# Expert tiles ordered by routing position, second-layer attention placed between tiles, second-layer MLPs after them

## What was changed

The order of the tiles is now that in which routing opens them: a tile of an expert is placed by the group whose rows first reach it. So the first 2(g+1)+7 tiles hold all rows of the groups up to g. The gathers of a group start when these tiles are stored. The first-choice gather still adds into `x`; the second-choice gather writes a buffer `y2` without adding, and DVE adds it. A static plan lists 34 positions of 4 steps each: 23 tiles, the MLPs of groups 0 to 5, an empty position, MLP 6, two empty ones, MLP 7. The attention of a group is issued at fixed steps between the chunks of whatever stands there; by the plan, groups 0 to 4 start theirs before the last tile's steps end, groups 5 to 7 after. DVE's multiplication of a tile's result by the routing weight becomes one instruction in place of four. The preparation of the MLP's weights is moved to earlier tiles.

```diff
-                    nc.tensor.matmul(acc[0:EXPERTS, 128:128 + P], before[:, GB, :], ones_r[:, :], start=True, stop=True)
...
+                    nc.tensor.matmul(acc[0:OPENINGS, 128:130], flat(counts[:, 1:, :]), ones_r[:, 0:2], start=True, stop=True)
+                    nc.tensor.matmul(acc[0:OPENINGS, 130:132], flat(counts[:, 0:GROUPS, :]), ones_r[:, 0:2], start=True, stop=True)
...
+                    nc.vector.tensor_tensor(opened[:, :], tiles_at[2][:, 0:1], tiles_at[2][:, 2:3], ALU.subtract).then_inc(t_tiles, 1)
...
+def tiles_before(g):
+    return 2 * (g + 1) + EXPERTS - 1
+
+class Plan:
+    JOBS = ([("tile", j) for j in range(TILES)] + [("mlp", g) for g in range(6)] +
+            [None, ("mlp", 6), None, None, ("mlp", 7)])
...
+    GATHER_EVERY, GATHERED = 9, 8
+    def __init__(self):
...
+        for g in range(GROUPS):
+            stored = FCH * (self.AT["tile", tiles_before(g) - 1] + 1) + 4
+            self.gather[g] = max(stored, self.gather[g - 1] + self.GATHER_EVERY) if g else stored
+            self.stat[g] = self.gather[g] + self.GATHERED
+            self.norm[g] = self.stat[g] + 2
+            wide = int(g < 5)
+            self.turn[g] = self.clear_of(2, self.norm[g] + 1 + wide)
+            self.scores[g] = self.turn[g] + 1 + wide
+            self.prob[g] = self.scores[g] + 3 + wide
+            self.out[g] = self.clear_of(1, self.prob[g] + 1 + wide)
+            self.mlp_norm[g] = FCH * (self.AT["mlp", g] - 2) + 1
...
             def _(pe):
...
-                for u in range(CHUNKS_ALL):
-                    j, c = divmod(u, FCH)
-                    down(u)
-                    if u + AHEAD < CHUNKS_ALL:
-                        up(u + AHEAD)
...
-                pe.wait_ge(prepared, 1)
-                for s in range(Slot.COUNT):
...
+                for s in range(PLAN.POSITIONS):
+                    p, c = divmod(s, FCH)
+                    down(s)
+                    up(s + AHEAD)
+                    if c == 1 and PLAN.job(p - 1)[0] == "tile":
+                        back(PLAN.job(p - 1)[1])
+                    for kind, n in PLAN.turns(s):
+                        turn(kind, n, p + 2)
...
+                    for g in PLAN.groups(PLAN.scores, s):
+                        pe.wait_ge(lora_used, 2)
                         pe.wait_ge(a_xT, g + 1)
...
             def _(dve):
...
-                    for b in range(GB):
-                        op = nc.vector.tensor_scalar(yo[j % 2][:, b, :], out_ps[:, b * DIM:(b + 1) * DIM],
-                                                     xs[j % BUFS][:, b, DIM:DIM + 1], None, ALU.mult)
-                    op.then_inc(yo_ready, 1)
+                    nc.vector.tensor_tensor(yo[j % 2][:, :, :], out_ps[:, :].rearrange("p (b d) -> p b d", b=GB),
+                                            xs[j % BUFS][:, :, DIM:DIM + 1].to_broadcast([P, GB, DIM]), ALU.mult).then_inc(yo_ready, 1)
...
+                    for g in PLAN.groups(PLAN.stat, s):
                         dve.wait_ge(y_first[g], 16 * GB)
                         dve.wait_ge(y_second[g], 16 * GB)
+                        own(nc.vector.tensor_tensor(x[:, batches(g), :], x[:, batches(g), :], y2[g % 2][:, :, :], ALU.add))
                         statistics(g, a_stats, a_mv, a_var)
...
             def _(pool):
...
+                    if n == 0 and b == 0:
+                        for i in range(2):
+                            pool.wait_ge(y_stored[i], 16 * ((tiles_before(g) + 1 - i) // 2))
+                        if g > 1:
+                            pool.wait_ge(a_var, g - 1)
...
-                for s in range(Slot.COUNT):
+                for s in range(PLAN.POSITIONS):
...
+                    for g in range(GROUPS):
+                        if PLAN.gather[g] <= s < PLAN.gather[g] + GB:
+                            for i in range(2):
+                                k = 2 * (s - PLAN.gather[g]) + i
+                                gather(g, k // GB, k % GB)
```

More of the change, by code:

```diff
@@ L433, in head_attention @@
         iota8 = sb("iota8", [P, EXPERTS])
[L434 to L441, removed]
+        counts = sb("counts", [P, GROUPS + 1, EXPERTS], F32R)
+        iota_tile = sb("iota_tile", [GROUPS * EXPERTS, TILES])
+        expert_row, blank_row = sb("expert_row", [1, GROUPS * EXPERTS]), sb("blank_row", [1, TILES])
+        tiles_at = [sb(f"tiles_at{i}", [GROUPS * EXPERTS, 4]) for i in range(3)]
+        opened, place = sb("opened", [GROUPS * EXPERTS, 1]), sb("place", [GROUPS * EXPERTS, 1])
+        told = sb("told", [GROUPS * EXPERTS, 3])
+        lies_at = sb("lies_at", [GROUPS * EXPERTS, TILES])
+        row_of = sb("row_of", [1, TILES])
         turned_wq, turned_wk = sb("turned_wq", [DIM, DIM]), sb("turned_wk", [DIM, CDIM])
@@ L633, in route_ranks @@
                     nc.tensor.matmul(route_ps[:, RANKS], above_r[:, :], flat(chosen[:, :, :]), start=True, stop=False)
-                    nc.tensor.matmul(route_ps[:, RANKS], ones_r[:, :], flat(before[:, 0:GB, :]), start=False, stop=True)\
+                    nc.tensor.matmul(route_ps[:, RANKS], ones_r[:, :], flat(before[:, :, :]), start=False, stop=True)\
                       .then_inc(r_rank, 1)
@@ L680, in tail @@
                     pe.wait_ge(t_tiles, 1)
[L681 to L685, removed]
+                    nc.tensor.matmul(acc[0:OPENINGS, START], above[0:OPENINGS, 0:OPENINGS], opened[:, :],
+                                     start=True, stop=True).then_inc(t_start, 1)
+                    value_fold(2)
+                    pe.wait_ge(t_lies, 1)
+                    for i, cols in enumerate(TOLD):
+                        mm = nc.tensor.matmul(acc[0:1, cols], told[:, i:i + 1], lies_at[:, :], start=True, stop=True)
+                    mm.then_inc(t_rows, 1)
+                    for g in range(3, GROUPS):
                         value_fold(g)
@@ L979, in tile_table @@
[L979 to L988, removed]
+                    own(nc.vector.tensor_scalar(tiles_at[1][:, :], tiles_at[0][:, :], ROUND, None, ALU.add))
@@ L990, in tail @@
+                    own(nc.vector.tensor_tensor(row_of[:, :], acc[0:1, TOLD[1]], row_of[:, :], ALU.subtract))
+                    own(nc.vector.tensor_tensor(row_of[:, :], row_of[:, :], blank_row[:, :], ALU.add))
+                    nc.vector.tensor_scalar(table[:, 1, :], row_of[:, :], float(TILE), None, ALU.mult)
                 def tail():
@@ new lines, with clear_of, job, chunk @@
+class Plan:
+    JOBS = ([("tile", j) for j in range(TILES)] + [("mlp", g) for g in range(6)] +
+            [None, ("mlp", 6), None, None, ("mlp", 7)])
+    AT = {job: p for p, job in enumerate(JOBS) if job}
+    POSITIONS = FCH * len(JOBS)
+    GATHER_EVERY, GATHERED = 9, 8
+    FIRST_PREPARED, LORA = 2, {(4, 3): 0, (6, 3): 1}
+    def __init__(self):
+        self.gather, self.stat, self.norm, self.turn, self.scores, self.prob, self.out, self.mlp_norm = ({} for _ in range(8))
+        for g in range(GROUPS):
[9 more added lines that the diff above has]
+            self.mlp_norm[g] = FCH * (self.AT["mlp", g] - 2) + 1
+    def clear_of(self, c, s):
+        return s + 1 if s % FCH == c else s
+    def job(self, p):
+        return self.JOBS[p] if 0 <= p < len(self.JOBS) and self.JOBS[p] else (None, None)
+    def chunk(self, s):
+        kind, n = self.job(s // FCH)
+        return kind, n, s % FCH
+    def earlier(self, p):
+        return next((self.JOBS[q] for q in range(p - 1, -1, -1) if self.JOBS[q] and (q - p) % 2 == 0), (None, None))
+    def turns(self, s):
+        kind, n = self.job(s // FCH + 2) if s % FCH == 2 else (None, None)
+        return [(kind, n)] * (kind is not None) + [("attention", g) for g in range(GROUPS) if self.turn[g] == s]
+    def groups(self, step, s):
+        return [g for g in range(GROUPS) if step[g] == s]
@@ L1269, in batches, with high_from_dve @@
+PLAN = Plan()
+def high_from_dve(c):
+    return c in (1, 2)
 def batches(g):
@@ L1294, in rest @@
         yo = [sb(f"yo{i}", [P, GB, DIM]) for i in range(2)]
+        y2 = [sb(f"y_second{i}", [P, GB, DIM]) for i in range(2)]
         b_fc, b_row = sb("b_fc", [P, FCH]), sb("b_row", [1, GTOK])
@@ L1368, in down @@
[L1368 to L1374, removed]
-                    nc.tensor.matmul(y, hi, h[0], start=(c == 0), stop=False)
-                    nc.tensor.matmul(y, lo, h[0], start=False, stop=False)
-                    mm = nc.tensor.matmul(y, hi, h[1], start=False, stop=(c == FCH - 1))
-                    if c == FCH - 1:
-                        mm.then_inc(y_mm, 1)
+                turn_read = {"tile": x_ready, "mlp": m_xT, "attention": a_xT}
@@ new lines, in _, with turn @@
+                out_read = {"tile": yo_ready, "attention": a_added}
+                turned_last, out_last = [], []
+                def turn(kind, n, p):
+                    if turned_last:
+                        last, k = turned_last.pop()
+                        pe.wait_ge(turn_read[last], k + 1)
+                    turned_last.append((kind, n))
```

(154 more changed lines are left out.)

300 lines of the change are left out of this document (101 added, 199 removed).

## The computation

```python
# layer 0
x = x + tanh(g_xattn[0]) * L0_xattn(layernorm(x), ctx)       # 16 heads of 64, LoRA on every projection
x = x + tanh(g_ffn[0])   * L0_ffn(layernorm(x))              # router, 8 experts, top 2 of them for each token
# layer 1
x = x + tanh(g_xattn[1]) * L1_xattn(layernorm(x), ctx)       # one head of 128
x = x + tanh(g_ffn[1])   * L1_ffn(layernorm(x))              # 128 -> 512 -> 128, fake-quantized weights + LoRA

# L0_ffn, the experts
logits = x @ router_w.T
top_v, top_i = top_k(logits, 2);  rw = softmax(top_v)
h = gelu(einsum('th,efh->etf', x, w1) + b1)
y = einsum('etf,ehf->eth', h, w2) + b2
out = einsum('eth,te->th', y, combine)                       # combine holds rw at the two experts of a token
```

## The kernel as it stood

| what | value |
|---|---|
| median of three runs | 947.45 us |
| the profiled execution | 946.35 us |
| its span in the profile | 944.6 us |
| busy PE (TensorE matmul) | 785.9 us (83%) |
| busy DVE (VectorE) | 635.3 us (67%) |
| busy ACT (ScalarE) | 527.7 us (56%) |
| busy POOL (GpSimd) | 420.6 us (45%) |
| mean granted TensorE clock | 0.915 |

### Profiler output for the unedited kernel

One profiled execution on the slowest core, in us unless ns is written; L12 is line 12 of the kernel. 1 busy time (PEld: TensorE's weight loads), 2 busy tenths in 40 slices (PEclk: granted clock), 3 DMA queues, 4 the chain that ended last, 5 costly groups with the idle time before them and its releaser, 6 DMA issues. The chain is left out here.

```text
span 944.6 us, 14572 instructions
## 1 busy us (share of the span) xinstructions
PE 785.9 (83%) x4406; PEld 659.4 (70%) x4406; DVE 635.3 (67%) x1947; ACT 527.7 (56%) x950; POOL 420.6 (45%) x638
## 2 busy tenths in 40 slices
PE   5899999999989999999899883999999214766778
PEld 4679888778778787888788672778878113545665
DVE  3778888788898888888887631878888212343332
ACT  1756665666656666666566452777777102443443
POOL 0035366556565665565654740000000468777710
PEclk8979999999999999999999976999999655887779
DMA  7523023233142232422411147667675212222201
GB/s 183 152 68 115 12 93 103 68 124 85 52 129 83 98 97 65 127 77 59 133 51 47 35 117 262 215 216 253 226 248 166 50 22 31 40 36 37 37 16 34
DMA packets 51014, 95.93 MB, mean 102 GB/s; under 512 B 13828, under 2 KB 33863, under 8 KB 46055
## 3 DMA queue, kind: packets, MB, share of 16 engines
q1 hardware_dynamic: 39511, 86.88, 29.8%
q0 software_dynamic: 11264, 8.43, 5.1%
q10 hardware_dynamic: 192, 0.06, 0.0%
HBM read 73.51 MB, written 46.52 MB: 127 GB/s over the span
## 5 line engine op out<-in xcount | busy, mean ns | idle before, releaser
L1048 POOL TENSOR_TENSOR prob<-expd,inv 128x464 f32<-128x464 f32 (+1 forms) x256 | 144.7, 584 | 174.8 <-DVE inv L843 164.1
L1674 POOL DMA_INDIRECT x_sb<-slot_outputs,slot_of_token x64 | 100.2, 1565 | 163.4 <-DMA slot_outputs<-yo 145.1
L602 PEld LDWEIGHTS acc<-vals,probT 120*128 120x128 f32 x1024 | 134.1, 191 | 7.3 <-issue 0.9
L602 PE MATMUL acc<-vals,probT 120*128 120x128 f32 x1024 | 135.2, 275 | 0.7 <-issue 0.7
L765 ACT ACTIVATE vals<-val_ps 116x512 f32<-116x512 f32 x128 | 76.4, 597 | 83.4 <-PE val_ps L550 83.3
L557 PE MATMUL probT_ps<-ident,prob 128*120 128x128 f32 x512 | 80.1, 279 | 33.8 <-POOL prob L1048 32.7
L861 DVE TENSOR_TENSOR keys_lo<-key_ps,keys_hi 128x464 fp32r<-128x464 f32 x123 | 78.2, 636 | 41.7 <-ACT keys_hi L781 41.5
L787 ACT ACTIVATE expd<-shifted 128x480 f32<-128x480 f32 x128 | 77.1, 602 | 42.4 <-DVE shifted L853 42.4
L840 DVE TENSOR_REDUCE total<-expd 128x4 f32<-128x464 f32 (+1 forms) x256 | 89.8, 392 | 9.6 <-issue 5.1
L853 DVE TENSOR_TENSOR shifted<-score_ps,top 128x464 f32<-128x464 f32 (+1 forms) x256 | 92.4, 403 | 4.4
L760 ACT ACTIVATE probT<-probT_ps 120x512 f32<-120x512 f32 x128 | 76.3, 596 | 34.0 <-PE probT_ps L557 33.4
(11 more groups left out here) (326 smaller groups left out, 1884.9 us busy)
## 6 DMA issues: line engine op xcount, KB each, us to landing
w<-expert_rows SPq DMA_DIRECT2D x23, 1026.5 KB, 5.8
slot_outputs<-in_x SPq DMA_DIRECT2D x96, 211.0 KB
expert_rows<-expert_split SPq DMA_DIRECT2D x16, 512.0 KB, 3.7
xs<-slot_rows SPq DMA_DIRECT2D x23, 258.0 KB, 2.7
slot_outputs<-yo SPq DMA_DIRECT2D x23, 256.0 KB, 2.0
slot_rows<-in_x SPq DMA_DIRECT2D x15, 258.0 KB, 4.1
vals<-vipa_scratch SPq DMA_DIRECT2D x128, 8.0 KB
expert_in<-in_w1T SPq DMA_DIRECT2D x8, 256.0 KB, 2.7
```

The source lines that it names most:

```text
L602: mm = nc.tensor.matmul(acc[:, b * DIM:(b + 1) * DIM], probT[:, h * TOK:(h + 1) * TOK], vals[s % 2][:, h * DIM:(h + 1) * DIM], start=(s == ...
L1048: op = nc.gpsimd.tensor_tensor(out, part, bcast(inv[:, u % 2, seg, :], n), ALU.mult)
L1674: nc.gpsimd.indirect_dma_start(x[:, g * GB + b, :], None, ys_dram[:, :], bass.IndirectOffsetOnAxis(ap=kept.slot_of[:, g, i:i + 1], axis=0) ...
```

## Timing with the edit

Change in run time: -7.1%.

The changed kernel takes 879.13 us (median of 4 runs, 877.17 to 884.42) against 947.8 us for the kernel before (median of four runs, one more than the three of the section on the time before). The ratio is 0.9288, with a 95% interval of 0.9238 to 0.9338. That is 7.1% faster. The profiled execution took 877.17 us, its span is 875.4 us.

A forecast was written before the change was run, and what follows sets the result against it. Tiles bound by TensorE; the stretch behind them, paced by GpSimd's gather issue, becomes TensorE-bound once gathers start under the tiles. Last tile near 770 us + 76 MLPs + 15 attention + 7 fill and drain = 868 us, range 845 to 892.

The forecast's parts named there:

- 118.5 us of issue: Behind the last tile, before the change: GpSimd issuing 64 gathers, 100.2 us plus 18.3 us of issue gaps, sets the pace.
- 30 us of delay: Tile stretch: attention of five groups added at 6 us each, 30 us, so the last tile ends near 770 us.
- a small bubble: Tile stretch: part of the 6 us charged for each group's attention, beside TensorE's work; not sized separately.
- VectorE's spare time, 2.7 us in 20: Tile stretch: VectorE has 2.7 us to spare in 20, the reason given for charging 6 us per group.
- 98 us predicted: Behind the last tile: eight MLPs 76 us, attention of three groups 15, filling and draining about 7.
- the mixed clock: Behind the last tile: two main MLP matmul groups, 42.8 + 33.5 us before, priced 9.5 us per group.
- Attention and the drain: Behind the last tile: three groups' attention at 5 us each, 15 us; filling and draining the last steps, about 7 us.
- the clock's gift: Behind the last tile: the MLP at full clock may give a few microseconds back; not in the sum.
- The way to the other side: Tile stretch: in-order waits expose about 20 us per group, eight add 160 us, near 976 us; slower given 0.02.

## Review

### Why the prediction was nearly right, and which term was mis-sized

The prediction was 868 us with a range of 845 to 892; measured were 879.13 us. The direction, the main cause and the range held. Two terms were off, in opposite directions, 20 us too little and 13 us too much, so a part of the nearness is luck.

**What makes the kernel faster.** GpSimd's issue of the 64 gathers left the path. Before, it could start only behind the last tile, and TensorE was busy there for only 120.5 of 207.4 us, partly at half clock. The prediction said that this issue leaves the path once the gathers run under the tiles. That is shown: with every gather held until all tiles were stored, and attention and MLPs behind them, the kernel took 934.79 us, a ratio to the kernel before of 0.9862. With the gathers early and attention and MLPs still behind the last tile it took 875.85 us, 0.9221. The whole change has 0.9288. The remaining 1.4 points (0.9862 against 1) are there with the gathers late. One candidate is the second gather being plain (963 ns in place of 1,565 ns for 32 of them); it was not tried alone. From the first tile's result to the end TensorE's idle time fell from 87.9 to 35.6 us, and its busy time from 261.9 to 243.3 us at a clock of 0.96 in both parts.

The prediction's 118.5 us of issue are little more than half of the 205 us behind the tiles. GpSimd's rows in the kernel before show how they still set the pace:

```profile
811.17 1.66 POOL L1674 DMA_INDIRECT x_sb<-slot_outputs,slot_of_token  x1 [0.18 <-issue]
...
828.05 0.23 POOL L1680 TENSOR_SCALAR m_veps<-m_mv 128x4 f32<-128x4 f32 x1 [2.20 <-DVE m_mv L1620]
...
830.91 1.66 POOL L1674 DMA_INDIRECT x_sb<-slot_outputs,slot_of_token  x1 [0.18 <-issue]
```

A group takes 19.7 us of its queue: 14.7 for eight gathers, 2.2 of waiting for VectorE's statistics, 2.9 for two inverse roots. Eight groups take 155.4 us, and 46.1 us follow behind the last gather.

**The last tile: 30 us of delay predicted, 50 measured.** This is the step that missed. The prediction charged 6 us for each of five groups' attention, "TensorE's work and a small bubble", and nothing for the gathers under the tiles; nor did it place any MLP work there. The stretch from the first to the last tile's result grew from 142.4 to 190.8 us, by 48.4. With the gathers early and all attention put behind the last tile it was 147.6 us. So the gathers cost about 5 us. The other 43.2 us are 26.7 us more busy time of TensorE and 16.5 us more idle time. The busy time is that of attention, of some 30 matmuls of the first MLP, and of tile matmuls at a clock of 0.96 instead of 1.00. Within it the idle time is the larger surprise: 3.3 us for each of five groups, more than the small bubble that 6 us left room for. The first group alone showed waits of 2.4 and 3.1 us on TensorE, behind a 4.1 us wait of VectorE for gathered rows.

**Which engine makes the bubbles.** The prediction argued from VectorE's spare time, 2.7 us in 20. Leaving out 7.4 us of VectorE's work in the tile stretch shortened the stretch by 3.8 us; leaving out the exponential's table took 13.6 us off ScalarE there and shortened it by 4.3 us. Neither gives back what it removed, and both differences are small beside the 5 to 8 us between runs of one kernel, so neither engine's load alone is the limit. Starting the first group's statistics three steps later shortened the stretch by 11.9 us, 7.2 us of it work that moved behind the stretch and 4.7 us idle time. This points to waits in in-order queues, each of which holds back the tile work queued behind it; that these make all 16.5 us was not shown.

**Behind the last tile: 98 us predicted, 85.4 measured.** The prediction put all eight MLPs there, at the mixed clock of the kernel before: 76 us for the two main matmul groups. At a clock near full they took 68.2 us, and 8.0 us of these ran before the last tile's result was finished, so 60.2 us are left. Attention and the drain were taken as 15 and 7 us; they and the MLPs' smaller parts make the other 25.2. The prediction named the clock's gift in words and left it out of the sum.

The terms add up: 868 + 18.4 (tiles) - 12.6 (behind them) + 1.7 (the first tile's result came that much later) is 875.5, beside a span of 875.4 us. The rest to 879.13 is run-to-run spread and the difference between span and time.

**What the change did not gain.** Its largest part, attention between the tiles, gave nothing by itself. With the gathers early and all attention behind the last tile the ratio was 0.9221 (0.9188 to 0.9253), no worse than the changed kernel's 0.9288 (0.9238 to 0.9338). 43.2 us less in the tiles were 43.4 us more behind them. The prediction did not ask this question; it took the placement as given. The Trainium skill, in "Perfetto Trace Analysis", section "Optimization Strategy", says that interleaving regimes with different most-contended engines may help. The runs agree for the gathers, whose engine was idle under the tiles (0.70 us busy in 142), and not for attention in this placement, whose engines were 75 to 99% busy there.

The way to the other side, every group exposing about 20 us and a time near 976 us, did not come about: all that was added to the tiles came to 8.6 us for each of five groups, beside the 5 us of the gathers.

### What to carry to other kernels

Look first for the engine that is idle in the busy stretch and alone in the slow one, and move only its work: here GpSimd's gathers, for about 5 us of cost under the tiles. Work for engines that were already 75 to 99% busy cost there about what it saved elsewhere, in the one placement that was tried; in the first group each wait in an in-order queue also delayed what stood behind it. When a stretch that idled becomes dense, price its matmuls at the clock of a dense stretch, from rows of one, and not at the mean of the idling one, and ask which of them will now run before the stretch begins.

### What the runs showed of the hardware that was not expected

- The same indirect gather of 128 rows of 512 bytes costs GpSimd 1,653 ns when it adds into its destination and 1,010 ns when it only writes (1,591 and 963 ns with all gathers behind the last tile).
- Gathers with GpSimd busy for 64.6 of 147.6 us and a DMA share of 0.76 slowed a stretch bound by TensorE by only about 5 us, nearly all of it TensorE's waits for the next tile's rows (4.8 us, against 0.3 without the gathers).
- In a dense stretch of the changed kernel TensorE waited 1.25 and 2.41 us within 6 us, and from about 681.7 to 688.4 us its granted clock was 0.51 (matmuls of 512 columns at 0.63 instead of 0.39 us), with a third wait of 3.10 us inside that. With the first group's statistics three steps later the clock stayed at 1.00 from 676 to 690 us. So a short bubble can cost more than its length: in those 6.7 us TensorE was busy for 3.6, of which, by estimate from the two clocks, some 1.8 would do at full clock.
